# A Mamba-style block with a mixture of LoRA experts on eight cores: the product of y with its gate moves from GpSimd to VectorE in all groups, with another order of calls

## The chip, the cores and the metric

The kernel runs on the 8 cores of one Trainium2 chip. Each core has TensorE (PE in the profile, its weight loads PEld), VectorE (DVE), ScalarE (ACT), GpSimd (POOL) and SyncE (SP, which here only issues DMA). The metric is the device time of the slowest core in microseconds.

## The reference

One adaLN block: modulation rows from c, a layer norm, a state-space layer (SSD) with a gate, and a feed-forward part of a base product and the best two of eight LoRA experts. What the change touches is inside the state-space layer:

```python
proj = input_states @ in_proj_w.T            # gate, xBC, dt
xBC = silu(conv4(xBC) + conv_b)              # -> hs, Bm, Cm, 8 groups
y = ssd(hs, A, Bm, Cm, D, dt, dt_bias)       # y_intra + y_inter + D * x
g = y * silu(gate)
gg = g.reshape(b, l, G, GS)                  # 8 groups of 1024 channels
var = mean(gg * gg, -1)
g = (gg * rsqrt(var + EPS)).reshape(b, l, INTER) * norm_w
return g @ out_w.T
```

Four sequences of 512 tokens and 128 heads of 64 channels in 8 groups are computed. The product y * silu(gate) is the step that moves.

## The kernel before

Each core has 256 tokens of one of the four sequences (2 tiles of 128) and also recomputes the 256 tokens ahead of them, as far as the state needs them. Everything runs over 8 groups g of 1024 channels and the two tiles m of a group; T = 2g + m counts the 16 steps. A step has two halves h of 512 channels (8 heads each).

The projection runs in blocks of 128 channels by 512 tokens, 10 to a group (one of B, one of C, which has 260 columns, and eight of x), five in each step: s = slot0(T) is a step's first, s + 4 its last. A block goes through `project` (TensorE, in fp16 high and low parts, three products each), `tap0` (ScalarE, reads the PSUM bank and writes z), `tap` 1 to 3 (VectorE, bank and z), `tanh` (ScalarE), `conv_out` (VectorE, th and z, both in SBUF), `x_transposes` (TensorE) and `x_evac` (ScalarE) two blocks later (LAG). The weights come in 512 KB pieces: ScalarE makes the high part (`heads_of`, L735) and VectorE the low part (`rest_of`, `split_lo`, L354: wx_lo and wg_lo of 1024 columns, wo_lo of two halves of 512).

For each half of a step GpSimd makes `x_dt` (L1407, on even T xw as well, L1412), `x_rest` (xdt_lo, L1418), `s_rest` (s_lo, L361), `x_times_D` (g_sb = D x, L1432) and `y_sum` (adds yin, L1438), on even T `scale_state` (L1445), and once for each group and half `prefix_x` (L1426). VectorE makes `weigh` (dec times the masked scores, L1081), `y_inter` (yin, L1038), `y_all` (g_sb plus the bank of `intra`, L1058) and `gate` (sg, L1066). Then comes `gate_product` (L368), g_sb = g_sb * sg: on GpSimd through `gated` for T < DVE_LAST = 14, on VectorE for the last two steps. ScalarE squares and sums its result (`squares`), GpSimd makes the factor from it (`rms`), ScalarE applies it (`norm`), and TensorE transposes it (`g_transposes`) and multiplies it with the output weights (`out_product`) in the next step.

Each engine's instructions stand in the order in which its own function `step(T)` calls them, written out by hand; semaphores alone tie the engines together. All buffers are rings of two or three (z 3, th 2, PSUM banks of the projection 3, sg and g_sb 2), so a step that comes late on one engine holds the others back within a block or two.

## Time and profile before

| | us |
|---|---|
| median of 3 runs (705.54 to 728.03) | 711.26 |
| profiled execution, its own time | 709.27 |
| its span on the slowest core, number 1 | 707.6 |
| spans of the eight cores | 695.3 to 707.6 |
| busy: TensorE, VectorE, ScalarE, GpSimd | 619.0, 607.3, 489.2, 403.2 |

The profile is of one execution on the slowest core. Busy time counts the records of instructions; those of TensorE overlap one another, so its busy time is more than the time that it needs. The idle time written beside an instruction is what its engine waited just ahead of it, with the instruction whose semaphore came last. The first 112 us are a prologue (modulation, layer norm, the first 12 blocks), the steps T = 0 to 15 follow to about 672 us, and the feed-forward part ends the program.

### The profile page before, as it was taken

Reading aid. Unit: us, or ns where it says so; the run is one execution under the profiler, and the core shown is the slowest. Engines: PE = TensorE matmul, PEld = TensorE weight load, DVE = VectorE, ACT = ScalarE, POOL = GpSimd, SP = SyncE. Lnnn points to the kernel's source line nnn. Section 1 sums busy time; section 2 is a strip of 40 time slices with the busy share of each in tenths; the row PEclk is TensorE's granted clock in tenths of the full one; section 3 lists DMA queues with packets and bytes.
Section 4 is the critical chain, followed back from the end, with each engine's and each line's share of the span. In section 5 each row is a group of like instructions: output and inputs, shape, how many; then the busy total and the mean of one; then the engine's idle time right before and its main releaser. Section 6 shows DMA issues by size and latency. Waiting matters only on the chain.

```text
span 707.6 us, 9846 instructions; the slowest of 8 cores (695.3 to 707.6 us)
## 1 busy us (share of the span) xinstructions
PE 619.0 (87%) x3268; PEld 305.9 (43%) x3268; DVE 607.3 (86%) x795; ACT 489.2 (69%) x908; POOL 403.2 (57%) x311
## 2 busy tenths in 40 slices
PE   3776988999999999999898998979897989788776
PEld 0333432454444554454444544544454445334333
DVE  3378976899898998999889989998999989947946
ACT  1554674767776796878777887878887878756521
POOL 1000049457683949575866587657866786746421
PEclk9888998878888889999999899999999999888989
DMA  8723334542534133533444243424342424046000
GB/s 249 230 88 97 123 90 149 119 149 90 138 120 153 19 106 131 137 123 94 145 120 149 90 149 120 149 90 150 119 150 90 149 90 149 31 148 160 36 0 31
DMA packets 26212, 83.48 MB, mean 118 GB/s; under 512 B 3121, under 2 KB 3761, under 8 KB 26034
## 3 DMA queue, kind: packets, MB, share of 16 engines
q1 hardware_dynamic: 25314, 82.25, 37.2%
q10 hardware_dynamic: 848, 0.60, 0.3%
q8 instruction: 27, 0.44, 0.3%
q14 instruction: 23, 0.19, 0.1%
HBM read 82.18 MB, written 0.66 MB: 117 GB/s over the span
## 4 chain that ended last, share of the span: by engine, by line
DVE 31%; PE 31%; POOL 15%; issue 12%; ACT 7%; DMA 3%; SPq 0%; ACTq 0%; POOLq 0%; DVEq 0%
DVE z L1006 9%; PE bank L468 7%; DVE wo_lo L354 7%; PE bank L470 6%; PE bank L469 6%; POOL s_lo L361 3%; PE bank L635 3%; DVE z L1024 3%; POOL g_sb L1438 2%; DMA raw<-in_w 2%; POOL g_sb L368 2%; DVE wx_lo L354 2%; DVE wg_lo L354 2%; POOL xdt_lo L1418 2%; POOL xall L1426 2%
## 5 line engine op out<-in xcount | busy, mean ns | idle before, releaser
L1006 DVE SCALAR_TENSOR_TENSOR z<-bank,conv_c,z 128x511 f32<-128x511 f32 (+3 forms) x240 | 171.2, 717 | 17.8 <-ACT z L751 13.9
L468 PE MATMUL bank<-hT_hi,wx_hi 128*128 128x512 f16 (+1 forms) x320 | 124.5, 389 | 4.0 <-DVE z L1006 3.5
L469 PE MATMUL bank<-hT_lo,wx_hi 128*128 128x512 f16 (+1 forms) x320 | 124.2, 388 | 0.0
L470 PE MATMUL bank<-hT_hi,wx_lo 128*128 128x512 f16 (+1 forms) x320 | 123.9, 387 | 0.0
L361 POOL TENSOR_TENSOR s_lo<-dec,s_hi 128x1024 f16<-128x1024 f32 x28 | 64.3, 2297 | 65.2 <-ACT s_hi L839 65.2
L1426 POOL TENSOR_TENSOR xall<-xall,pw 128x512 f32<-128x512 f32 x32 | 41.4, 1313 | 95.9 <-DMA cdec<-cdec_dram 75.9
L760 ACT ACTIVATE th<-z 128x512 f32<-128x512 f32 x80 | 48.5, 606 | 52.7 <-DVE z L1006 52.2
L751 ACT ACTIVATE z<-bank,conv_c 128x512 f32<-128x512 f32 x80 | 59.8, 749 | 35.2 <-PE bank L470 34.9
L822 ACT ACTIVATE dec<-dec,cols 128x128 f32<-128x128 f32 x256 | 77.8, 388 | 0.0
L354 DVE SCALAR_TENSOR_TENSOR wo_lo<-raw,nw,wo_hi 128x512 f16<-128x512 f32 x64 | 74.3, 1200 | 0.0
L1418 POOL TENSOR_TENSOR xdt_lo<-xdt,xdt_hi 128x512 f16<-128x512 f32 x32 | 47.0, 1469 | 30.9 <-ACT xdt_hi L847 30.9
L1024 DVE SCALAR_TENSOR_TENSOR z<-th,z 128x512 f32<-128x512 f32 x64 | 63.1, 985 | 0.1
L496 PE MATMUL bank<-ident,z 128*128 128x128 f32 x256 | 42.5, 293 | 22.4 <-DVE z L1024 9.4
L354 DVE SCALAR_TENSOR_TENSOR wx_lo<-raw,wx_hi 128x1024 f16<-128x1024 f32 x40 | 54.3, 1361 | 6.1 <-ACT wx_hi L735 6.1
L1438 POOL TENSOR_TENSOR g_sb<-g_sb,yin 128x512 f32<-128x512 f32 x32 | 49.1, 1536 | 16.7 <-DVE yin L1038 15.5
L468 PE MATMUL bank<-wo_hi,gT_hi 128*128 128x512 f16 x128 | 51.8, 405 | 7.6 <-DVE wo_lo L354 6.2
L782 ACT ACTIVATE xall<-bank 128x512 f32<-128x512 f32 x64 | 37.7, 588 | 29.4 <-PE bank L496 29.2
L468 PEld LDWEIGHTS bank<-hT_hi,wx_hi 128*128 128x128 f16 x320 | 32.6, 102 | 48.5 <-issue 17.5
L368 POOL TENSOR_TENSOR g_sb<-g_sb,sg 128x512 f32<-128x512 f32 x28 | 50.3, 1798 | 5.2 <-DVE sg L1066 5.2
L468 PE MATMUL bank<-wg_hi,hT_hi 128*128 128x512 f16 x128 | 52.5, 410 | 0.0
L735 ACT ACTIVATE wx_hi<-raw 128x1024 f16<-128x1024 f32 x40 | 41.9, 1051 | 14.9 <-DMA raw<-in_w 14.7
L469 PE MATMUL bank<-wg_lo,hT_hi 128*128 128x512 f16 x128 | 51.9, 406 | 0.0
(193 smaller groups left out, 1465.9 us busy)
## 6 DMA issues: line engine op xcount, KB each, us to landing
raw<-in_w SPq DMA_DIRECT2D x104, 512.0 KB, 8.0
dec<-cum_dram SPq DMA_DIRECT2D x32, 512.0 KB, 5.8
wo_hi<-in_wmod SPq DMA_DIRECT2D x6, 512.0 KB, 9.0
wo_lo<-in_wmod SPq DMA_DIRECT2D x6, 512.0 KB, 7.8
xall<-in_x SPq DMA_DIRECT2D x4, 256.0 KB, 4.6
wg_hi<-in_wb SPq DMA_DIRECT2D x1, 1024.0 KB, 8.9
...
```

The source lines that it names most:

```text
L354: ins = V.scalar_tensor_tensor(lo, r, scale, hi, op0=ALU.mult, op1=ALU.subtract)
L361: e.tensor_tensor(s_lo[:, h, :], dec[:, h, :], s_hi[:, h, :], ALU.subtract).then_inc(slo_done, 1)
L368: e.tensor_tensor(gh, gh, sg[:, h, :], ALU.mult).then_inc(gm_done, 1)
L468: mm(out_ap, ah, bh, start=(k == 0), stop=False)
L469: mm(out_ap, ah, bl, start=False, stop=False)
L470: last = mm(out_ap, al, bh, start=False, stop=(k == n_k - 1))
L751: A(z[:, n % 3, 0:w], proj[pos % NPB][:, 0:w], ACT.Identity, bias=conv_b(g, j), scale=conv_w(g, j, 3)).then_inc(tap0_done, 1)
L822: r = A(dec[:, h, k * P:(k + 1) * P], dec[:, h, k * P:(k + 1) * P], ACT.Relu, bias=minus_cum[:, k:k + 1])
L1006: V.scalar_tensor_tensor(z[:, n % 3, s:w], proj[pos % NPB][:, 0:w - s], conv_w(g, j, 3 - s), z[:, n % 3, s:w], op0=ALU.mult, op1=ALU.add). ...
L1024: V.scalar_tensor_tensor(dst, th[:, n % 2, lo:w], 1.0, z[:, n % 3, lo:w], op0=ALU.add, op1=ALU.mult).then_inc(xc_done, 1)
L1418: G.tensor_tensor(xdt_lo[:, h, :], xdt[:, h, :], xdt_hi[:, h, :], ALU.subtract).then_inc(xlo_done, 1)
L1438: G.tensor_tensor(gh, gh, yin[:, h, :], ALU.add).then_inc(ysum_done, 1)
```

## The change

`gate_product` is called by VectorE in every step, right behind `gate(T, 0)` for the first half and, for the second, some way behind `gate(T, 1)`, just ahead of `conv_out(s + 3)`. GpSimd's `gated` is gone. Beside that, calls stand in another order on TensorE, ScalarE, VectorE and GpSimd, and GpSimd's x_times_D has two waits of its own. The arithmetic is the same.

```diff
 TensorE, step(T)
                 project(s)
-                x_transposes(s - LAG)
                 inter(T, 0)
                 intra(T, 0)
+                x_transposes(s - LAG)
                 gate(T, 0)
...
                 project(s + 1)
+                x_transposes(s + 1 - LAG)
-                project(s + 2)
                 if m == 0:
                     g_transposes(T - 1, 0)
+                project(s + 2)
                 inter(T, 1)
+                x_transposes(s + 2 - LAG)
                 if m == 1:
                     g_transposes(T - 1, 0)
-                x_transposes(s + 1 - LAG)
-                x_transposes(s + 2 - LAG)
                 intra(T, 1)
 ScalarE, step(T)
                 tap0(s)
+                x_evac(s - LAG)
                 squares(T - 1, 1)
-                x_evac(s - LAG)
...
+                gT_head(T - 1, 1)
                 x_head(T + 1, 0)
                 heads_of(3)
-                heads_of(4)
-                gT_head(T - 1, 1)
+                tanh(s + 2)
                 squares(T, 0)
                 gate_tanh(T, 1)
-                tanh(s + 2)
+                heads_of(4)
                 tap0(s + 3)
...
+                tap0(s + 4)
                 x_evac(s + 4 - LAG)
-                tap0(s + 4)
 VectorE, step(T)
                 gate(T, 0)
+                gate_product(dve, V, T, 0)
+                if T >= DVE_LAST:
+                    scores_rest(dve, V, T, 1)
+                mask_scores(T + 1)
                 if m == 0:
                     prefix_state(g, 1)
...
                 tap(s + 2, 2)
-                y_all(T, 1)
                 weigh(T + 1, 0)
...
                 conv_out(s + 2)
+                y_all(T, 1)
                 gate(T, 1)
-                if T >= DVE_LAST:
-                    gate_product(dve, V, T, 1)
...
-                if T == 0:
-                    late_modulation()
+                gate_product(dve, V, T, 1)
                 conv_out(s + 3)
                 rest_of(5)
                 rest_of(6)
...
+                if T == 0:
+                    late_modulation()
 GpSimd
             def x_times_D(T, h):
+                if T == 1:
+                    pool.wait_ge(modcol_done, 4)
+                pool.wait_ge(tx_free, last_x(T // MT, h) + 1)
                 wait_pos(pool, tg_done, 2 * (T - 2) + h + 1)
...
-            def gated(T, h):
-                if T < DVE_LAST:
-                    gate_product(pool, G, T, h)
...
                 x_dt(T, 1)
+                x_times_D(T, 0)
                 rms(T - 1)
-                x_times_D(T, 0)
                 y_sum(T, 0)
+                x_times_D(T, 1)
                 scale_state(T, 0)
-                x_times_D(T, 1)
...
+                x_dt(T + 1, 0)
+                x_rest(T, 1)
+                s_rest(T, 1)
                 if m == 1:
                     prefix_x(g + 1, 0)
-                x_rest(T, 1)
-                s_rest(T, 1)
-                x_dt(T + 1, 0)
-                gated(T, 0)
                 y_sum(T, 1)
                 scale_state(T, 1)
                 x_rest(T + 1, 0)
                 s_rest(T + 1, 0)
-                gated(T, 1)
```

The queues at the places that matter, step 7 to 8. VectorE around the gate of the first half of step 8, before (z<-th is conv_out, sg the gate, state<-bank prefix_state, sc mask_scores):

```order
L1058 SCALAR_TENSOR_TENSOR g_sb<-bank,g_sb 128x512
L1024 SCALAR_TENSOR_TENSOR z<-th,z 128x512
L1066 SCALAR_TENSOR_TENSOR sg<-thg,bank 128x512
L1044 COPY state<-bank 128x512
L1073 TENSOR_TENSOR sc<-bank,tri 128x128
L1006 SCALAR_TENSOR_TENSOR z<-bank,conv_c,z 128x511
```

and now:

```order
L1058 SCALAR_TENSOR_TENSOR g_sb<-bank,g_sb 128x512
L1024 SCALAR_TENSOR_TENSOR z<-th,z 128x512
L1066 SCALAR_TENSOR_TENSOR sg<-thg,bank 128x512
L368 TENSOR_TENSOR g_sb<-g_sb,sg 128x512
L1073 TENSOR_TENSOR sc<-bank,tri 128x128
L1044 COPY state<-bank 128x512
L1006 SCALAR_TENSOR_TENSOR z<-bank,conv_c,z 128x511
```

The product of the first half stands right behind the gate, and mask_scores ahead of prefix_state.

VectorE at the end of step 7, before (BT<-th is conv_out of the B block, acc the accumulation of the output):

```order
L354 SCALAR_TENSOR_TENSOR wx_lo<-raw,wx_hi 128x1024
L1044 COPY state<-bank 128x512
L1024 SCALAR_TENSOR_TENSOR BT<-th,z 128x512
L354 SCALAR_TENSOR_TENSOR wx_lo<-raw,wx_hi 128x1024
L1092 SCALAR_TENSOR_TENSOR acc<-bank,acc 128x512
L1006 SCALAR_TENSOR_TENSOR z<-bank,conv_c,z 128x259
```

and now:

```order
L354 SCALAR_TENSOR_TENSOR wx_lo<-raw,wx_hi 128x1024
L1044 COPY state<-bank 128x512
L368 TENSOR_TENSOR g_sb<-g_sb,sg 128x512
L1024 SCALAR_TENSOR_TENSOR BT<-th,z 128x512
L354 SCALAR_TENSOR_TENSOR wx_lo<-raw,wx_hi 128x1024
L1092 SCALAR_TENSOR_TENSOR acc<-bank,acc 128x512
L1006 SCALAR_TENSOR_TENSOR z<-bank,conv_c,z 128x259
```

The product of the second half stands between prefix_state and conv_out.

GpSimd from the end of step 7 into step 8, before:

```order
L368 TENSOR_TENSOR g_sb<-g_sb,sg 128x512
L1426 TENSOR_TENSOR xall<-xall,pw 128x512 x2
L1407 TENSOR_TENSOR xdt<-xall,cols 128x512
L1412 TENSOR_TENSOR xw<-xdt,cols 128x512
L1460 TENSOR_TENSOR rs_tmp<-sumsq 128x1
L1462 TENSOR_SCALAR rs_tmp<-rs_tmp 128x1
L1466 TENSOR_TENSOR rstd<-rs_tmp,neghalf 128x1
L1432 TENSOR_TENSOR g_sb<-xall,dcol 128x512
L1438 TENSOR_TENSOR g_sb<-g_sb,yin 128x512
L1445 TENSOR_TENSOR state<-state,cdec 128x512
L1432 TENSOR_TENSOR g_sb<-xall,dcol 128x512
L1418 TENSOR_TENSOR xdt_lo<-xdt,xdt_hi 128x512
```

and now, from the prefix_x on:

```order
L1425 TENSOR_TENSOR xall<-xall,pw 128x512 x2
L1406 TENSOR_TENSOR xdt<-xall,cols 128x512
L1411 TENSOR_TENSOR xw<-xdt,cols 128x512
L1433 TENSOR_TENSOR g_sb<-xall,dcol 128x512
L1457 TENSOR_TENSOR rs_tmp<-sumsq 128x1
L1459 TENSOR_SCALAR rs_tmp<-rs_tmp 128x1
L1463 TENSOR_TENSOR rstd<-rs_tmp,neghalf 128x1
L1439 TENSOR_TENSOR g_sb<-g_sb,yin 128x512
L1433 TENSOR_TENSOR g_sb<-xall,dcol 128x512
L1446 TENSOR_TENSOR state<-state,cdec 128x512
L1406 TENSOR_TENSOR xdt<-xall,cols 128x512
L1417 TENSOR_TENSOR xdt_lo<-xdt,xdt_hi 128x512
```

The product ahead of prefix_x (xall<-xall,pw) is gone, D x (g_sb<-xall,dcol) stands ahead of rms (rs_tmp, rstd), and xdt of the next tile ahead of xdt_lo.

ScalarE at the end of step 7 (dec is the decay of the next tile, xall<-bank x_evac, z<-bank tap0), before:

```order
L822 ACTIVATE dec<-dec,cols 128x128 x8
L830 ACTIVATE dec<-dec 128x1024
L782 ACTIVATE xall<-bank 128x4x128
L751 ACTIVATE z<-bank,conv_c 128x260
L751 ACTIVATE z<-bank,conv_c 128x512
L807 ACTIVATE junk,sumsq<-g_sb 128x512
L782 ACTIVATE Btok<-bank 128x512
```

and now:

```order
L822 ACTIVATE dec<-dec,cols 128x128 x8
L830 ACTIVATE dec<-dec 128x1024
L751 ACTIVATE z<-bank,conv_c 128x260
L782 ACTIVATE xall<-bank 128x4x128
L751 ACTIVATE z<-bank,conv_c 128x512
L782 ACTIVATE Btok<-bank 128x512
L807 ACTIVATE junk,sumsq<-g_sb 128x512
```

tap0 of the last block (260 columns) stands ahead of the x_evac, and x_evac of the B block (Btok) ahead of the squares.

## Rows read from the trace of the kernel before

**Rows 1.** The page, part 1: busy us, share of the span, instructions of each engine.

```profile
PE 619.0 (87%) x3268; PEld 305.9 (43%) x3268; DVE 607.3 (86%) x795; ACT 489.2 (69%) x908; POOL 403.2 (57%) x311
```

**Rows 2.** Busy time by stretch: two pairs of steps; PEclk is the granted clock.

```profile
188.00:263.00 75.00, 74.22 (x380) 37.12 (x379) 69.12 (x84) 56.55 (x106) 50.21 (x38) 0.81 0.37 114
412.50:485.40 72.90, 66.28 (x390) 34.28 (x389) 69.66 (x85) 58.14 (x109) 52.27 (x39) 0.98 0.37 125
```

**Rows 3.** Timeline of VectorE, steps 8 and 9: start, duration; in brackets idle before.

```profile
412.97 2.19 DVE L1006 SCALAR_TENSOR_TENSOR z<-bank,conv_c,z 128x259 f32<-128x259 f32 x4 [0.58 <-ACT z L751]
...
422.14 0.69 DVE L1058 SCALAR_TENSOR_TENSOR g_sb<-bank,g_sb 128x512 f32<-128x512 f32 x1 [1.24 <-POOL g_sb L1438]
...
433.77 0.69 DVE L1058 SCALAR_TENSOR_TENSOR g_sb<-bank,g_sb 128x512 f32<-128x512 f32 x1 [0.58 <-POOL g_sb L1438]
```

**Rows 4.** Timeline of VectorE, steps 7 and 8: instructions with both inputs in SBUF.

```profile
398.04 1.40 DVE L354 SCALAR_TENSOR_TENSOR wo_lo<-raw,nw,wo_hi 128x512 f16<-128x512 f32 x2
...
404.33 0.68 DVE L1024 SCALAR_TENSOR_TENSOR z<-th,z 128x512 f32<-128x512 f32 x1
...
409.49 1.17 DVE L1024 SCALAR_TENSOR_TENSOR BT<-th,z 128x512 f32<-128x512 f32 x1
410.58 1.21 DVE L354 SCALAR_TENSOR_TENSOR wx_lo<-raw,wx_hi 128x1024 f16<-128x1024 f32 x1
```

**Rows 5.** VectorE grouped by line and shape, 115 to 632 us: busy us, mean ns.

```profile
L354 DVE SCALAR_TENSOR_TENSOR wo_lo<-raw,nw,wo_hi 128x512 f16<-128x512 f32 x56 | 66.8, 1232 | 0.0
L1024 DVE SCALAR_TENSOR_TENSOR z<-th,z 128x512 f32<-128x512 f32 x56 | 57.0, 1017 | 0.1
...
L1006 DVE SCALAR_TENSOR_TENSOR z<-bank,conv_c,z 128x510 f32<-128x510 f32 x61 | 45.2, 742 | 0.7
L354 DVE SCALAR_TENSOR_TENSOR wx_lo<-raw,wx_hi 128x1024 f16<-128x1024 f32 x32 | 44.7, 1398 | 6.1 <-ACT wx_hi L735 6.1
L354 DVE SCALAR_TENSOR_TENSOR wg_lo<-raw,wg_hi 128x1024 f16<-128x1024 f32 x28 | 44.6, 1593 | 0.0
L1081 DVE TENSOR_TENSOR dec<-dec,sc 128x1024 f32<-128x1024 f32 x28 | 37.5, 1340 | 0.0
```

**Rows 6.** Timeline of VectorE, step 14: its own products and the rows behind.

```profile
640.34 1.64 DVE L368 TENSOR_TENSOR g_sb<-g_sb,sg 128x512 f32<-128x512 f32 x1
641.91 0.28 DVE L1073 TENSOR_TENSOR sc<-bank,tri 128x128 f32<-128x128 f32 x1
...
649.42 0.69 DVE L368 TENSOR_TENSOR g_sb<-g_sb,sg 128x512 f32<-128x512 f32 x1
650.03 0.68 DVE L1051 TENSOR_TENSOR state<-state,bank 128x512 f32<-128x512 f32 x1
```

**Rows 7.** GpSimd: the products' group on the page, part 5, and its timeline.

```profile
L368 POOL TENSOR_TENSOR g_sb<-g_sb,sg 128x512 f32<-128x512 f32 x28 | 50.3, 1798 | 5.2 <-DVE sg L1066 5.2
...
394.14 1.27 POOL L368 TENSOR_TENSOR g_sb<-g_sb,sg 128x512 f32<-128x512 f32 x1
...
407.83 2.28 POOL L368 TENSOR_TENSOR g_sb<-g_sb,sg 128x512 f32<-128x512 f32 x1
412.55 2.04 POOL L1426 TENSOR_TENSOR xall<-xall,pw 128x512 f32<-128x512 f32 x2 [2.45 <-ACT xall L782]
...
419.90 2.14 POOL L1438 TENSOR_TENSOR g_sb<-g_sb,yin 128x512 f32<-128x512 f32 x1
...
440.79 2.13 POOL L361 TENSOR_TENSOR s_lo<-dec,s_hi 128x1024 f16<-128x1024 f32 x1 [4.03 <-ACT s_hi L839]
```

**Rows 8.** Timeline of ScalarE, end of step 7.

```profile
411.90 0.58 ACT L782 ACTIVATE xall<-bank 128x512 f32<-128x512 f32 x1
412.37 1.43 ACT L751 ACTIVATE z<-bank,conv_c 128x260 f32<-128x260 f32 x2
```

**Rows 9.** Timeline of VectorE, step 0: start of late_modulation.

```profile
143.69 0.17 DVE L1100 COPY mod_sb<-bank 128x8 f32<-128x8 f32 x1 [0.78 <-PE bank L642]
```

More of the change, by code:

```diff
@@ L862, in step @@
                 tap0(s)
+                x_evac(s - LAG)
                 squares(T - 1, 1)
-                x_evac(s - LAG)
                 tanh(s - 1)
+                if T == 0:
+                    copy_row(4)
                 heads_of(0)
                 x_head(T, 1)
-                if T == 0:
-                    copy_row(4)
+                tanh(s)
                 gate_tanh(T, 0)
-                tanh(s)
                 s_head(T, 1)
@@ L879, in step @@
                 tanh(s + 1)
-                if T == 0:
-                    copy_row(5)
                 heads_of(2)
@@ L885, in step @@
                 x_evac(s + 2 - LAG)
+                gT_head(T - 1, 1)
                 x_head(T + 1, 0)
                 heads_of(3)
-                heads_of(4)
-                gT_head(T - 1, 1)
+                if T == 0:
+                    copy_row(5)
+                tanh(s + 2)
                 squares(T, 0)
                 gate_tanh(T, 1)
-                tanh(s + 2)
+                heads_of(4)
                 tap0(s + 3)
@@ L1169, in step @@
                 gate(T, 0)
+                gate_product(dve, V, T, 0)
+                if T >= DVE_LAST:
+                    scores_rest(dve, V, T, 1)
+                mask_scores(T + 1)
                 if m == 0:
                     prefix_state(g, 1)
-                if T >= DVE_LAST:
-                    scores_rest(dve, V, T, 1)
-                    gate_product(dve, V, T, 0)
-                mask_scores(T + 1)
                 tap(s + 1, 1)
@@ L1193, in step @@
                 conv_out(s + 2)
+                y_all(T, 1)
                 gate(T, 1)
-                if T >= DVE_LAST:
-                    gate_product(dve, V, T, 1)
                 tap(s + 3, 1)
@@ L1206, in step @@
                     scores_rest(dve, V, T + 1, 0)
-                if T == 0:
-                    late_modulation()
+                gate_product(dve, V, T, 1)
                 conv_out(s + 3)
@@ L1211, in step @@
                 rest_of(6)
-                if T == 1:
-                    dve.wait_ge(gate_st, 16)
                 if T == NT - 1:
@@ L1217, in step @@
                         mixed_so_far(i)
+                if T == 0:
+                    late_modulation()
+                if T == 1:
+                    dve.wait_ge(gate_st, 16)
                 if T - 1 < NT - MT:
@@ L1429, in x_times_D @@
             def x_times_D(T, h):
+                if T == 1:
+                    pool.wait_ge(modcol_done, 4)
+                pool.wait_ge(tx_free, last_x(T // MT, h) + 1)
                 wait_pos(pool, tg_done, 2 * (T - 2) + h + 1)
@@ L1473, in step @@
                 x_dt(T, 1)
+                x_times_D(T, 0)
                 rms(T - 1)
-                x_times_D(T, 0)
                 y_sum(T, 0)
+                x_times_D(T, 1)
                 scale_state(T, 0)
-                x_times_D(T, 1)
-                if T == 1:
-                    pool.wait_ge(modcol_done, 4)
+                x_dt(T + 1, 0)
+                x_rest(T, 1)
+                s_rest(T, 1)
                 if m == 1:
                     prefix_x(g + 1, 0)
-                x_rest(T, 1)
-                s_rest(T, 1)
-                x_dt(T + 1, 0)
-                gated(T, 0)
                 y_sum(T, 1)
```

## The prediction

> **What bounds the kernel now.** I read the page's busy table first [rows 1]: TensorE has 619.0 us of work records and VectorE 607.3 us in a span of 707.6 us. That is too close to decide by, and TensorE's records overlap one another, so I went to stretches. Two steps T (an even one and an odd one) take 72 to 75 us together; there are seven such pairs between about 115 and 632 us. The stretch view of two of them [rows 2] shows two kinds. In the pair from 188 us TensorE is busy 74.2 of 75.0 us at a granted clock of 0.81, so TensorE is the bound there. In the pair from 412.5 us TensorE is busy 66.3 of 72.9 us at 0.98, and VectorE 69.7 of 72.9 us: VectorE is the bound, with 3.2 us idle. The timeline of VectorE says what most of these are [rows 3]: 0.58 us before the taps at 412.97 (ScalarE's tap0 is late), 1.24 us before y_all(T,0) at 422.14 and 0.58 us before y_all(T,1) at 433.77 (GpSimd's y_sum is late). So the question is how much the change puts into a queue that is full, and how much it takes out of it.
>
> The second thing to see is that VectorE's records hold waiting. An instruction of VectorE with both inputs in SBUF is longer while GpSimd works. Unblocked, conv_out takes 0.68 us, two halves of wo_lo 1.40 (0.68 to 0.70 each), and wx_lo, as every instruction of 1024 columns, 1.21 [rows 4]. Over the seven pairs wo_lo takes 1.232 on average, conv_out 1.017, wx_lo 1.398, wg_lo 1.593 and weigh 1.340 us [rows 5]. Counts times stretch: 56 x 0.55 = 30.9, 56 x 0.34 = 18.9, 32 x 0.19 = 6.0, 28 x 0.38 = 10.7 and 28 x 0.13 = 3.6, together 70.1 us in 200 instructions: 0.35 us each, 10.0 us in a pair. Taps of 510 columns, one input of which is in PSUM, show none of it: 0.742 us on average [rows 5], with GpSimd busy or not.
>
> **The change, part by part. Added to VectorE:** 28 products (4 of the 32 are there already). The nearest rows are those four, of which two are shown [rows 6]. Three take 0.68 to 0.69 us and hold the queue 0.61 us (649.42 to 650.03); one, met by a GpSimd instruction, lasts 1.64 and holds it 1.57 us (640.34 to 641.91). These are the ends: 28 x 0.61 = 17 us and 28 x 1.57 = 44 us. The four run at the end of the program, where GpSimd has less to do, so I take the queue time plus the mean stretch of the loop: 0.60 + 0.35 = 0.95 us, 28 x 0.95 = **+26.6 us**. Nothing covers it in a pair like that from 412.5 us.
>
> **Removed from GpSimd:** 28 products of 1.798 us on average, 50.3 of its 403.2 us [rows 1, 7], 12.5%. If VectorE's stretch goes with GpSimd's load, 12.5% of 70.1 us go: **-8.8 us**. The bounds: nothing, if other GpSimd instructions move up into the place of the products, and twice that, since the product meets VectorE where it is dense; one such meeting is in the rows, BT at 409.49, which lasts 1.17 us beside the product begun at 407.83 [rows 4, 7]. I take the middle, as no row favours an end.
>
> The Trainium skill (SBUF — State Buffer, "SBUF: two separate sides") says that VectorE instructions with two SBUF inputs and GpSimd instructions hold one pair of ports as an exclusive lock for the whole instruction. The trace agrees: the 1.17 us of BT are the rest of the product's record and then 0.5 to 0.6 us of its own.
>
> **Waits that go.** y_all(T,1) now stands behind weigh and conv_out, just ahead of the gate, and GpSimd has no product ahead of y_sum(T,1): its 0.58 us go. tap0(s+4) stands ahead of the last x_evac on ScalarE, so the 0.58 us before the taps at 412.97 go too [rows 3, 8]. 7 x 1.16 = **-8.1 us**; at most all idle, 7 x 3.2 = 22 us, at least nothing.
>
> **A wait that grows.** The same move delays that x_evac by tap0(s+4), some 0.5 us of the 1.43 that the two tap0 take together [rows 8]. Behind x_evac hangs GpSimd's longest unbroken run: it waits 2.45 us for it, starts prefix_x at 412.55 [rows 7], and comes to y_sum(T,0), behind prefix_x, x_dt, rms and x_times_D, at 419.90, to end it at 422.04 [rows 7]; VectorE's y_all(T,0) waits for just that [rows 3]. The product that GpSimd loses lies ahead of the 2.45 us wait, so its absence doesn't start the run earlier. 7 x 0.5 = **+3.5 us** (between 0 and 7).
>
> **Moves with one answer, at nothing.** On ScalarE tanh(s+2), squares and gate_tanh(T,1) go ahead of heads_of(4); s_hi of the next tile comes about 1 us later, and GpSimd's s_lo with it, ahead of which GpSimd sits idle 4.03 us [rows 7]. gT_head(T-1,1) goes ahead of x_head(T+1,0), whose reader on GpSimd is not waited for either. rms goes behind x_times_D, with the same sum ahead of y_sum. x_dt(T+1,0) goes ahead of x_rest(T,1) and makes s_lo(T,1), and so intra(T,1), about 1 us later; y_all(T,1), which needs it, is itself several us later. On TensorE intra goes ahead of x_transposes, and g_transposes ahead of project(s+2), which can cost it the end of norm; TensorE has 6.6 us free in the pair [rows 2], and if that cover were gone the two would cost about 1 us in a step. GpSimd's two new waits are for signals it has waited for already, and SyncE's queue is the same. late_modulation (T = 0) goes behind three other instructions, and the 0.78 us ahead of it go [rows 9]: **-0.8 us**. In the pair from 188 us TensorE is the bound, so its share of the terms above, (26.6 - 8.8 - 8.1 + 3.5) / 7 = 1.9 us, is hidden: **-1.9 us**.
>
> **The sum:** 26.6 - 8.8 - 8.1 + 3.5 - 0.8 - 1.9 = +10.5 us. The profiled execution's own time is 709.27 us (its span of 707.6 and 1.7 around it), so 719.8 us. It lies 2.0 us below the median of the runs, 711.26 us, less than these runs differ among themselves. The forecast is 720 us, 1.2% above that median. A measurement of this kernel can tell about 2%, 14.2 us, from no change: the bounds are 697.0 and 725.5 us.
>
> **Rivals.**
> 1. *The products are blocked (slower).* The first product of a step stands right behind the gate, where GpSimd works without a pause after 412.55 [rows 7]. If each waits as the one at 640.34 did, they cost 44.0 us, and with the other terms (-16.1) the change costs 27.9 us: 737 us. For it: the one product of four that met such a run of GpSimd. Against it: the three others, and the second product of a step, near which GpSimd has its 4.03 us of idle. It passes 725.5 from 1.15 us per product (28 x 1.15 = 32.2).
> 2. *The order frees more than it adds (faster).* Products at 0.61 us (17.1), a stretch shorter by a quarter (2.5 us a pair, 17.5) and all 22 us of idle gone give -22 us, 687 us. A part of it as a mechanism: each product held what VectorE and GpSimd contend for about 1.27 us on GpSimd when unblocked (394.14) [rows 7] and holds it 0.60 us on VectorE; if that were the bound, 28 x 0.67 = 19 us would go, 690 us. Against it: GpSimd sits idle 2.45 and 4.03 us at a stretch [rows 7], which the engine that is always next at a full resource would not do.
> 3. *Something else sets the pace (no change).* If TensorE, at 87% busy, set it in all pairs as it does from 188 us, the added work would be hidden and the time stay at 709 us. Against it: 3.2 us of idle on VectorE against TensorE's 6.6 in the pair from 412.5 us [rows 2].
>
> In the words of the Trainium skill's same section, rival 2 is a bound by the shared pair of ports; the row of GpSimd's 4.03 us idle speaks against it.
>
> **How the numbers follow.** My sum with its unknown terms near their middles, 711 to 725 us: 0.50. Rival 1: 0.20. Rival 3: 0.15. Rival 2: 0.12. The last 0.03 lie between rival 2 and no change. So faster by over 2% has 0.12, slower 0.20, and within 2% 0.68. The range goes up into rival 1, to 733 us (1.42 us per product), and down past rival 3 to 698 us; some 0.12 lie below it and 0.08 above.
>
> **What the profile would show.** 32 products on VectorE of 0.9 to 1.0 us on average; conv_out down from 1.017 to about 0.97 us and wo_lo from 1.232 to 1.17; a wait of y_all for GpSimd once in a pair, of 1.5 to 2 us, and none ahead of the taps of 259 columns; VectorE over 97% busy in a pair, the pair about 74.5 us long, and GpSimd near 350 us in all. "Nothing covers it" is wrong if the pairs keep their length with VectorE's idle as it is; the stretch term, if conv_out or wo_lo lose over 0.15 us; the wait that grows, if y_all(T,0) waits for nothing. The likeliest way to be wrong is the stretch: some 34 instructions of a pair can meet GpSimd's better or worse by 2 us in another order, and no row of the kernel before shows that order.

## The result and the profile after

The changed kernel takes 749.65 us (median of four runs, 749.13 to 775.81), the kernel before 711.38 us on the same chip (705.54 to 728.03). The ratio is 1.056, with a 95% interval of 1.048 to 1.065: **slower by 5.6%**, where 720 us and a range of 698 to 733 were forecast. In a part of the executions of every kernel the cores of a die show a lower granted clock and the time is some per cent longer; medians and ranges here include them, ratios leave them out.

The page's first part, after, answers to [rows 1]:

```profile
PE 607.2 (81%) x3268; PEld 302.4 (40%) x3268; DVE 629.2 (84%) x823; ACT 489.8 (66%) x908; POOL 358.7 (48%) x283
```

VectorE has 28 more instructions and 21.9 us more busy time, GpSimd 44.5 us less. The span grew by 39.7 us, so busy time explains little more than half of it at most. The pair that answers to the second of [rows 2] (stretch view, core 1, granted clock third from the end):

```profile
429.96:508.27 78.31, 68.32 (x389) 35.28 (x388) 72.50 (x90) 58.34 (x109) 45.67 (x35) 0.93 0.37 116
```

VectorE is busy 72.50 of 78.31 us: it now idles 5.8 us where it idled 3.2. Its groups between 115 and 668 us answer to [rows 5]:

```profile
L354 DVE SCALAR_TENSOR_TENSOR wo_lo<-raw,nw,wo_hi 128x512 f16<-128x512 f32 x56 | 62.9, 1161 | 0.0
L1024 DVE SCALAR_TENSOR_TENSOR z<-th,z 128x512 f32<-128x512 f32 x56 | 57.8, 1033 | 0.2 <-ACT th L760 0.2
L354 DVE SCALAR_TENSOR_TENSOR wx_lo<-raw,wx_hi 128x1024 f16<-128x1024 f32 x32 | 45.5, 1423 | 6.2 <-ACT wx_hi L735 6.2
...
L1081 DVE TENSOR_TENSOR dec<-dec,sc 128x1024 f32<-128x1024 f32 x28 | 44.6, 1594 | 0.0
L354 DVE SCALAR_TENSOR_TENSOR wg_lo<-raw,wg_hi 128x1024 f16<-128x1024 f32 x28 | 44.4, 1585 | 0.0
L368 DVE TENSOR_TENSOR g_sb<-g_sb,sg 128x512 f32<-128x512 f32 x28 | 22.6, 807 | 1.5
```

The product (L368) takes 0.807 us on average, less than the 0.95 forecast. weigh (dec) went from 1.340 to 1.594 us, and the halves of wo_lo from 1.232 to 1.161. The idle time is the larger news. VectorE from 425 to 515 us, its products and every wait over 0.3 us:

```profile
435.74 1.21 DVE L354 SCALAR_TENSOR_TENSOR wx_lo<-raw,wx_hi 128x1024 f16<-128x1024 f32 x1
438.98 0.69 DVE L1058 SCALAR_TENSOR_TENSOR g_sb<-bank,g_sb 128x512 f32<-128x512 f32 x1 [2.03 <-POOL g_sb L1439]
...
462.26 0.93 DVE L368 TENSOR_TENSOR g_sb<-g_sb,sg 128x512 f32<-128x512 f32 x1
...
479.80 0.86 DVE L368 TENSOR_TENSOR g_sb<-g_sb,sg 128x512 f32<-128x512 f32 x1
480.58 0.28 DVE L1073 TENSOR_TENSOR sc<-bank,tri 128x128 f32<-128x128 f32 x1
...
487.37 0.69 DVE L1038 TENSOR_TENSOR yin<-bank,cols 128x512 f32<-128x512 f32 x1 [1.29 <-PE bank L544]
488.87 0.69 DVE L1031 TENSOR_TENSOR gT_lo<-bank,gT_hi 128x512 f16<-128x512 f32 x1 [0.81 <-ACT gT_hi L791]
...
491.28 0.75 DVE L1006 SCALAR_TENSOR_TENSOR z<-bank,conv_c,z 128x511 f32<-128x511 f32 x1 [1.12 <-ACT z L751]
...
502.52 2.29 DVE L354 SCALAR_TENSOR_TENSOR wx_lo<-raw,wx_hi 128x1024 f16<-128x1024 f32 x1
```

The wait for GpSimd at 438.98 is the one the prediction named. The three in the odd step, 3.2 us together, are not in the kernel before, where yin at the same place follows the taps at once:

```profile
467.45 0.68 DVE L1038 TENSOR_TENSOR yin<-bank,cols 128x512 f32<-128x512 f32 x1
```

The three lead to TensorE, whose timeline around 481 us shows where they begin:

```profile
475.28 0.38 PE L470 MATMUL bank<-hT_hi,wx_lo 128*128 128x512 f16 x1
481.00 1.09 PE L496 MATMUL bank<-ident,z 128*128 128x128 f32 x4 [5.35 <-DVE sc L1073]
481.88 0.63 PE L468 MATMUL bank<-hT_hi,wx_hi 128*128 128x512 f16 x1
482.31 0.63 PE L469 MATMUL bank<-hT_lo,wx_hi 128*128 128x512 f16 x1
...
485.30 0.53 PE L470 MATMUL bank<-hT_hi,wx_lo 128*128 128x512 f16 x1
485.66 0.38 PE L468 MATMUL bank<-hT_hi,wx_hi 128*128 128x512 f16 x1
485.88 0.38 PE L469 MATMUL bank<-hT_lo,wx_hi 128*128 128x512 f16 x1
486.09 0.38 PE L470 MATMUL bank<-hT_hi,wx_lo 128*128 128x512 f16 x1
486.31 1.02 PE L544 MATMUL bank<-state,CT 128*128 128x512 f32 x2
```

x_transposes(s + 1 - LAG) writes into the bank that scores(T + 1) filled, and VectorE's mask_scores (sc, 480.58) empties that bank behind the gate and now behind the new product. Before, the call stood behind project(s + 2) and inter(T, 1), so by then the bank was nearly free (waits of 2.5 us at most, below). Now it stands ahead of them, and TensorE stops for 5.35 us with both queued behind it. Then comes a second price. The 512-column matmuls of project(s + 2) start 0.43 us apart until 485.30 and 0.21 to 0.22 apart after that. The stretches behind the wait show why, first of after (core 1), then of before (core 3) at the same place in two pairs:

```profile
402.87:406.87 4.00, 4.00 (x12) 2.01 (x13) 4.00 (x4) 2.88 (x9) 4.00 (x3) 0.50 0.00 1
481.00:485.00 4.00, 4.00 (x12) 2.01 (x13) 4.00 (x4) 2.87 (x9) 4.00 (x3) 0.50 0.02 5
```

```profile
304.18:308.18 4.00, 3.04 (x37) 2.01 (x38) 4.00 (x3) 3.34 (x10) 3.86 (x4) 1.00 0.21 47
449.99:453.99 4.00, 3.04 (x37) 2.02 (x38) 4.00 (x3) 3.33 (x10) 3.86 (x4) 1.00 0.20 53
```

Granted clock 0.50 is the lower level, 1.2 GHz. It reads 0.50 behind all seven of these waits of after (5.1 to 7.4 us long), and 1.00 in five of the seven places of before (core 3), where TensorE waits 0.45 to 0.97 us; in the other two, with 1.6 and 2.0 us, it reads 0.82 and 0.83. The eight intervals from 481.88 to 485.30 take 3.42 us instead of 8 x 0.215 = 1.72, so inter(T, 1) ends about 1.7 us later, and VectorE's yin waits 1.29 us for it. The waits by pair of engines (total, times, longest; core 1), after and before:

```profile
PE bank L496 <- DVE sc L1073: 43.6, 7, 7.4
ACT gT_hi L791 <- PE bank L519: 39.0, 13, 7.8
DVE yin L1038 <- PE bank L544: 12.1, 8, 2.2
```

```profile
ACT gT_hi L791 <- PE bank L519: 7.1, 5, 2.6
PE bank L496 <- DVE sc L1073: 5.2, 5, 2.5
```

**How the span adds up.** GpSimd's second xw of the second and of the last pair, on core 3 of before and then of after, marks six pairs:

```profile
185.56 1.84 POOL L1412 TENSOR_TENSOR xw<-xdt,cols 128x512 f32<-128x512 f32 x1
...
619.35 1.04 POOL L1412 TENSOR_TENSOR xw<-xdt,cols 128x512 f32<-128x512 f32 x1
```

```profile
194.78 1.84 POOL L1411 TENSOR_TENSOR xw<-xdt,cols 128x512 f32<-128x512 f32 x1
...
664.58 1.04 POOL L1411 TENSOR_TENSOR xw<-xdt,cols 128x512 f32<-128x512 f32 x1
```

433.8 us became 469.8: 72.3 and 78.3 us a pair, **6.0 us more in each**. With 9.2 us up to the first mark (7.2 of them in the first pair) and 3.8 behind the last, core 3 went from 695.3 to 744.3 us, +49.0. The slowest core, which is the metric, grew by 39.7 only, since core 1 of before ran at a mean clock of 0.908 and took 707.6 us; those of after lie within 4 us of each other.

### The profile page after: what moved, and what is told of

Same layout as the page of the kernel before. It is cut to its first block, busy times and chain, and to the rows that moved or that the text cites. A ratio compares the mean times of both kernels' runs of the same rounds, so it can differ in the third digit from the quotient of the medians.

```text
span 747.3 us, 9875 instructions; the slowest of 8 cores (743.3 to 747.3 us)
## 1 busy us (share of the span) xinstructions
PE 607.2 (81%) x3268; PEld 302.4 (40%) x3268; DVE 629.2 (84%) x823; ACT 489.8 (66%) x908; POOL 358.7 (48%) x283
## 4 chain that ended last, share of the span: by engine, by line
DVE 40%; PE 21%; issue 15%; POOL 11%; ACT 10%; DMA 2%; SPq 0%; ACTq 0%; DVEq 0%; POOLq 0%
DVE z L1006 11%; DVE z L1024 5%; PE bank L468 4%; PE bank L469 4%; DVE wg_lo L354 4%; PE bank L470 4%; DVE wo_lo L354 4%; POOL s_lo L361 2%; DVE g_sb L368 2%; PE bank L635 2%; DVE wx_lo L354 2%; POOL xall L1425 2%; PE bank L496 2%; DVE dec L1081 2%; ACT z L751 2%
## 5 line engine op out<-in xcount | busy, mean ns | idle before, releaser
L1006 DVE SCALAR_TENSOR_TENSOR z<-bank,conv_c,z 128x511 f32<-128x511 f32 (+3 forms) x240 | 170.5, 715 | 14.8 <-ACT z L751 11.5
L468 PE MATMUL bank<-hT_hi,wx_hi 128*128 128x512 f16 (+1 forms) x320 | 126.4, 395 | 8.1 <-DVE z L1006 4.3
L469 PE MATMUL bank<-hT_lo,wx_hi 128*128 128x512 f16 (+1 forms) x320 | 125.8, 393 | 0.0
L361 POOL TENSOR_TENSOR s_lo<-dec,s_hi 128x1024 f16<-128x1024 f32 x28 | 69.1, 2466 | 81.0 <-ACT s_hi L839 81.0
L751 ACT ACTIVATE z<-bank,conv_c 128x512 f32<-128x512 f32 x80 | 59.6, 745 | 28.2 <-PE bank L470 27.5
L354 DVE SCALAR_TENSOR_TENSOR wo_lo<-raw,nw,wo_hi 128x512 f16<-128x512 f32 x64 | 70.2, 1136 | 0.5 <-ACT wo_hi L735 0.5
L1417 POOL TENSOR_TENSOR xdt_lo<-xdt,xdt_hi 128x512 f16<-128x512 f32 x32 | 45.3, 1416 | 52.4 <-ACT xdt_hi L847 52.4
L1439 POOL TENSOR_TENSOR g_sb<-g_sb,yin 128x512 f32<-128x512 f32 x32 | 41.1, 1283 | 43.9 <-DVE yin L1038 43.8
L496 PEld LDWEIGHTS bank<-ident,z 128*128 128x128 f32 x256 | 32.7, 150 | 72.3 <-issue 55.3
L1081 DVE TENSOR_TENSOR dec<-dec,sc 128x1024 f32<-128x1024 f32 x32 | 51.8, 1620 | 4.3 <-ACT dec L830 4.3
L468 PE MATMUL bank<-wg_hi,hT_hi 128*128 128x512 f16 x128 | 50.7, 396 | 0.0
L469 PE MATMUL bank<-wo_lo,gT_hi 128*128 128x512 f16 x128 | 50.5, 395 | 0.0
```

What stands on the lines that cost most here:

```text
L354: ins = V.scalar_tensor_tensor(lo, r, scale, hi, op0=ALU.mult, op1=ALU.subtract)
L361: e.tensor_tensor(s_lo[:, h, :], dec[:, h, :], s_hi[:, h, :], ALU.subtract).then_inc(slo_done, 1)
L468: mm(out_ap, ah, bh, start=(k == 0), stop=False)
L469: mm(out_ap, ah, bl, start=False, stop=False)
L496: r = tr(xbank[:, i * P:(i + 1) * P], src[:, t * P:(t + 1) * P], ident[:])
L751: A(z[:, n % 3, 0:w], proj[pos % NPB][:, 0:w], ACT.Identity, bias=conv_b(g, j), scale=conv_w(g, j, 3)).then_inc(tap0_done, 1)
```

## The ledger of a pair, and the theories

Each kernel's pair was split in the same way, as a mean over three pairs in a row on one core or two. *Idle* is VectorE's. *Stretch* is what its instructions without a PSUM input last beyond columns/960 + 0.065 us each, plus 0.085 once per record: the 0.68 us of 512 columns and the 1.21 us of 1024 in [rows 4] fit that, the two halves of wo_lo there (1.40 us) lie 0.12 us above it. *Rest* is what is left: the instructions themselves. On the chips of these runs some cores were granted less clock (0.84 to 0.89), so pairs are taken from cores at 0.91 or more (order alone: 0.90). On cores with less clock a pair of several kernels is 1 to 2 us longer (up to 77.3 us with the products only, at 0.893). Pairs of one kernel on one core differ by 1 us as well, at times by 2, those of the order alone by up to 5, so a few tenths in this table say nothing.

| kernel | pair us | idle | stretch | rest |
|---|---|---|---|---|
| before | 72.5 | 2.7 | 10.2 | 59.6 |
| after | 78.5 | 5.0 | 11.2 | 62.3 |
| x_transposes back | 76.1 | 2.1 | 11.8 | 62.2 |
| products only | 75.0 | 2.0 | 10.6 | 62.3 |
| order only | 79.2 | 6.2 | 13.0 | 60.0 |
| x_transposes early | 74.3 | 4.8 | 9.7 | 59.8 |
| y_all late | 72.9 | 1.8 | 11.5 | 59.6 |
| odd product | 73.6 | 2.5 | 10.8 | 60.2 |
| GpSimd back | 77.5 | 2.0 | 13.2 | 62.3 |
| ScalarE back | 74.8 | 2.6 | 9.9 | 62.3 |
| small product | 71.8 | 2.8 | 9.3 | 59.7 |
| GpSimd order | 74.2 | 2.6 | 12.0 | 59.6 |
| ScalarE order | 76.8 | 1.6 | 12.9 | 62.3 |
| tanh back | 76.0 | 2.3 | 11.5 | 62.3 |

After less before, +6.0 us: +2.7 of work (four products at 0.60 us; the rest is mostly two pauses of 0.18 us between the gate and the product right behind it), +2.3 of idle, +1.0 of stretch, of which 0.5 is the products' own. The main theory, before any experiment: the moved x_transposes costs the idle, and the products cost their own time. The rivals: the products cost it all, blocked by GpSimd; or another moved call (ScalarE's, GpSimd's) does. The runs below test these.

## The experiments

**1. after, x_transposes back.**

```diff
                 project(s + 1)
-                x_transposes(s + 1 - LAG)
...
                 inter(T, 1)
+                x_transposes(s + 1 - LAG)
                 x_transposes(s + 2 - LAG)
```

> The changed kernel with one call moved back: TensorE's x_transposes(s + 1 - LAG) again behind project(s + 2) and inter(T, 1). Theory A (TensorE, standing at this call in odd steps until VectorE's mask_scores frees the bank, holds back inter(T, 1), the gate's and the next blocks' products, and VectorE then waits for them 3.2 us in each pair of steps): the 5.35 us wait of TensorE before the transposes falls below 1 us, VectorE's 1.29, 0.81 and 1.12 us of idle in the odd step go, a pair falls from 78.3 to about 75 us, and the time from 750 to about 728 us. Theory B (VectorE's queue is the bound, the 28 products and the stretch of its two-input instructions are the whole loss, and TensorE's wait is covered): 745 to 750 us.

Measured: 741.4 us (740.0 to 744.5) against 720.0 of before (706.7 to 744.7), ratio 1.043 (1.029 to 1.057). The pair is 76.1 us, 2.4 shorter, and all three waits of the odd step are gone; VectorE, core 1, shows one wait over 0.3 us from 395 to 475 us:

```profile
429.52 0.69 DVE L1058 SCALAR_TENSOR_TENSOR g_sb<-bank,g_sb 128x512 f32<-128x512 f32 x1 [2.03 <-POOL g_sb L1439]
```

Idle fell by 2.9 us and stretch rose by 0.6. The call is a real cause, but not the whole: 3.6 us of a pair's 6.0 stay, and the time is far above the 728 us expected. The cores differ: the two at 0.93 span 726 and 728 us, the six at 0.85 span 737 to 743.

**2. before, products only.** All products on VectorE at their new places; nothing else moved.

```diff
                 gate(T, 0)
+                gate_product(dve, V, T, 0)
...
+                gate_product(dve, V, T, 1)
                 if T == 0:
                     late_modulation()
...
-                gated(T, 0)
-                gated(T, 1)
```

> The kernel before with nothing but the products moved: all 32 on VectorE, at the places of the changed kernel (behind gate(T, 0), and ahead of conv_out(s + 3)); every other call as before. Theory A (the new order costs the larger part): the pair costs only the products, 4 x 0.75 us, less what waits of 0.58 us they fill: 0 to 2.5 us a pair, 711 to 729 us, with no long wait of TensorE. Theory B (the products themselves with their stretch cost it): 740 us or more.

Measured: 731.9 us (724.7 to 735.8), ratio 1.027 (0.987 to 1.068). The interval also allows no change at all, so the pair decides. It is 75.0 us, +2.5: work +2.7, stretch +0.4, idle -0.7. The products' mean is 0.819 us (slowest core, number 6):

```profile
L368 DVE TENSOR_TENSOR g_sb<-g_sb,sg 128x512 f32<-128x512 f32 x28 | 22.9, 819 | 1.5
```

So the first rival, blocked products at 1.57 us, is out. Of the stretch of 10.6 us, 0.5 is the products' own; the other instructions keep 10.1 of their 10.2. Products alone account for 2.5 of the 6.0 us; the order takes the rest.

**3. after, order only.** The changed order with the products left on GpSimd.

```diff
                 gate(T, 0)
-                gate_product(dve, V, T, 0)
                 if T >= DVE_LAST:
+                    gate_product(dve, V, T, 0)
...
-                gate_product(dve, V, T, 1)
+                if T >= DVE_LAST:
+                    gate_product(dve, V, T, 1)
...
+                gated(T, 0)
                 y_sum(T, 1)
...
                 s_rest(T + 1, 0)
+                gated(T, 1)
```

> The changed kernel's order of calls with the products of steps 0 to 13 on GpSimd again, where the kernel before had them (ahead of y_sum(T, 1) and at the end of the step). Theory A: TensorE waits at x_transposes(s + 1 - LAG) some 4.5 to 5.5 us in each odd step as well, and the time is 725 to 738 us, well above that of before. Theory B: about that of before, 705 to 715 us.

Measured: 750.1 us (749.6 to 752.0), ratio 1.055 (1.041 to 1.069), as slow as the whole change without a product moved, and above what either theory gave. The three pairs of the ledger (core 7) make 79.2 us with 6.2 us of idle, and TensorE waits 32.1 us for sc, seven times. Single pairs go from 74.9 to 81.6 us, the mean over the last four pairs of all cores is 78.3: the new order costs about 6 to 7 us a pair when the products stay on GpSimd, against 3.5 when they don't. Its price and the products' don't add.

**4. before, x_transposes early.** That one call moved, as the change moves it.

```diff
                 project(s + 1)
+                x_transposes(s + 1 - LAG)
...
-                x_transposes(s + 1 - LAG)
                 x_transposes(s + 2 - LAG)
```

> The kernel before with one call moved: x_transposes(s + 1 - LAG) on TensorE right behind project(s + 1). Theory A: TensorE waits for mask_scores 4 to 5 us in each odd step with project(s + 2) and inter(T, 1) behind it; VectorE waits 2 to 3.5 us more in a pair: 726 to 736 us. Theory B: no change, 705 to 715 us.

Measured: 727.3 us (724.0 to 742.7) against 720.0. The pair is 74.3 us, +1.8, and its idle +2.1. The waits on core 1 (first two rows) and the stretch behind one of them (third) show the mechanism of after in a kernel where nothing else differs:

```profile
PE bank L496 <- DVE sc L1073: 32.5, 7, 5.5
...
ACT gT_hi L791 <- PE bank L519: 26.6, 11, 3.4
```

```profile
457.69:461.69 4.00, 4.00 (x12) 2.01 (x13) 4.00 (x3) 2.88 (x9) 3.86 (x4) 0.50 0.13 55
```

Waits of 4.3 to 5.5 us, and the clock at 0.50 to 0.63 behind each. Shown both ways: +1.8 alone, -2.4 in reverse.

**5. before, y_all late.** y_all(T, 1) behind conv_out.

```diff
-                y_all(T, 1)
                 weigh(T + 1, 0)
...
                 conv_out(s + 2)
+                y_all(T, 1)
                 gate(T, 1)
```

> The kernel before with one call moved: VectorE's y_all(T, 1) behind conv_out(s + 2), ahead of gate(T, 1). Theory D (this part of the order is sound): the 0.58 us wait of y_all(T, 1) goes and nothing takes its place, 0.5 us a pair, 3 to 4 us below the kernel before. Rival (the queue behind it turns the gain into another wait or into stretch): no change, or up to 4 us more.

Measured: 727.4 us (721.7 to 729.2) against 720.1 (712.7 to 731.4), no gain. The pair is 72.9 us: idle -0.9, stretch +1.3. The 0.58 us wait that goes comes back, since the instructions ahead now meet GpSimd elsewhere: on core 4 wx_lo from 1.382 to 1.557 us, weigh from 1.378 to 1.638.

**6. before, odd product.** Experiment 5 and the second product of odd steps on VectorE: one per pair.

```diff
+                if m == 1 and T < DVE_LAST:
+                    gate_product(dve, V, T, 1)
...
-                gated(T, 1)
+                if m == 0:
+                    gated(T, 1)
```

> The kernel of e6 with one product in four on VectorE: that of the second half in odd steps, ahead of conv_out(s + 3), where VectorE waited 0.58 us for ScalarE a little later and where GpSimd's product stretched BT to 1.17 us. Theory E (a product costs nothing where it fills a wait): 0.66 us added, 0.58 of wait and 0.49 of stretch gone, 5 to 7 us below the kernel before. Rival (each product costs its 0.66 us and its stretch wherever it stands): 1 to 3 us above e6.

Measured: 725.5 us (724.8 to 727.9) against 720.1, no gain. The pair is 73.5 to 74.0 us, 0.6 to 1.1 more than in experiment 5. The product's 0.6 us of work stay: the stretch falls by 0.7 us and the idle time rises by 0.7.

**7. x_transposes back, GpSimd back.** x_rest, s_rest and prefix_x ahead of x_dt again.

```diff
-                x_dt(T + 1, 0)
+                if m == 1:
+                    prefix_x(g + 1, 0)
                 x_rest(T, 1)
                 s_rest(T, 1)
-                if m == 1:
-                    prefix_x(g + 1, 0)
+                x_dt(T + 1, 0)
```

> The kernel of e1 with GpSimd's x_rest(T, 1), s_rest(T, 1) again ahead of x_dt(T + 1, 0), prefix_x ahead of them on odd steps. Theory C: TensorE's 2.7 us wait for s_lo in the even step falls to 1.5 to 2 us, but VectorE doesn't wait for it, so the pair stays at 76.4 us within 0.4. Rival (GpSimd's order is the second cost): a pair of about 75.2 us, 8 us under e1.

Measured: 744.6 us (741.3 to 750.6), ratio 1.037 (1.016 to 1.058). The pair is 77.5 us, 1.4 more than in experiment 1, all of it stretch (wg_lo from about 1.58 us to 1.83). GpSimd's new order is right for the rest of the new order.

**8. x_transposes back, ScalarE back.** ScalarE's whole order of before. The diff shows its second half; besides, x_evac(s - LAG) goes behind squares(T - 1, 1) again, gT_head(T - 1, 1) behind heads_of(4), and tanh(s) behind gate_tanh(T, 0). That last exchange belongs to the change, though neither its diff above nor the prediction shows it.

```diff
-                tanh(s + 2)
+                heads_of(4)
                 squares(T, 0)
                 gate_tanh(T, 1)
-                heads_of(4)
+                tanh(s + 2)
...
-                tap0(s + 4)
                 x_evac(s + 4 - LAG)
+                tap0(s + 4)
```

> The kernel of e1 with ScalarE's step in the order of the kernel before (tap0 and x_evac, tanh, squares, the high parts and x_head at their old places). Theory C (ScalarE's new order is the second cost: s_hi comes over 1 us later, so that GpSimd's s_lo meets VectorE's wx_lo and wg_lo of the same step, whose rows of 2.30 and 2.05 us stood at 1.22 and 1.81 before; and the later x_evac makes y_all(T,0) wait 2.03 us): stretch down from 12.2 to about 11, y_all's wait to 1.2 to 1.5 us, 0.6 us of idle back ahead of the taps of 259 columns, a pair from 76.4 to about 75.2 us, the time some 8 us under e1. Rival (GpSimd's order is the second cost, x_dt ahead of x_rest and s_rest): no change against e1.

Measured: 742.8 us (730.1 to 745.2), ratio 1.029 (1.004 to 1.054); core 1, at clock 0.934, spans 713.3 us where experiment 1's core at 0.937 has 726.3. The pair is 74.8 us, 1.3 less than in experiment 1 (stretch -1.9, idle +0.5) and nearly that with the products alone. GpSimd's s_lo is over before VectorE comes to wx_lo; in after (last row of the first fence) it starts 0.9 us ahead of the wx_lo at 502.52, which lasts 2.29:

```profile
402.59 2.13 POOL L361 TENSOR_TENSOR s_lo<-dec,s_hi 128x1024 f16<-128x1024 f32 x1 [5.20 <-ACT s_hi L839]
...
501.60 2.13 POOL L361 TENSOR_TENSOR s_lo<-dec,s_hi 128x1024 f16<-128x1024 f32 x1 [6.68 <-ACT s_hi L839]
```

```profile
404.99 1.22 DVE L354 SCALAR_TENSOR_TENSOR wx_lo<-raw,wx_hi 128x1024 f16<-128x1024 f32 x1
...
419.31 0.69 DVE L1058 SCALAR_TENSOR_TENSOR g_sb<-bank,g_sb 128x512 f32<-128x512 f32 x1 [2.03 <-POOL g_sb L1439]
```

The second row of the last fence matters too: tap0 is behind x_evac again, and y_all(T, 0) still waits 2.03 us.

**9. before, small product.** GpSimd's products cut to 8 columns.

```diff
-                    gate_product(pool, G, T, h)
+                    gh = g_sb[:, T % 2, h * CH:h * CH + 8]
+                    G.tensor_tensor(gh, gh, sg[:, h, 0:8], ALU.mult)
```

> The kernel before with GpSimd's products of steps 0 to 13 cut to 8 of 512 columns, so that most of y is not multiplied with its gate: left out is the work itself. It measures what VectorE gains when GpSimd loses it. Theory F (stretch follows GpSimd's load, as predicted): stretch from 10.2 to 9.0 us a pair or less, the pair 71.2 us. Theory G (it is set by where the instructions meet): stretch stays within 0.5 us of 10.2 and the pair at 72 to 72.5 us.

Measured: 703.9 us (700.4 and 707.4) against 709.7. The pair is 71.8 us, 0.7 less than before, and the stretch is 9.3 on core 2 and 9.4 as a mean of all cores, where before has 10.2 in both. GpSimd is busy 47 us of a pair in place of 53. This lies between the two theories: with 12% of GpSimd's busy time, 0.8 us or 8% of the stretch goes. Two of these products on GpSimd's timeline, core 2:

```profile
393.92 1.21 POOL L1456 TENSOR_TENSOR g_sb<-g_sb,sg 128x8 f32<-128x8 f32 x1
...
427.95 0.20 POOL L1456 TENSOR_TENSOR g_sb<-g_sb,sg 128x8 f32<-128x8 f32 x1
```

VectorE at the first of them:

```profile
393.84 1.22 DVE L354 SCALAR_TENSOR_TENSOR wx_lo<-raw,wx_hi 128x1024 f16<-128x1024 f32 x1
...
395.57 0.68 DVE L1024 SCALAR_TENSOR_TENSOR BT<-th,z 128x512 f32<-128x512 f32 x1
```

The same eight columns take 0.20 us beside a tap of VectorE, which reads PSUM, and 1.21 us when they come 0.08 us behind the start of wx_lo, whose end they share. That is the exclusive lock on the shared ports of the Trainium skill (SBUF — State Buffer, "SBUF: two separate sides"), which one instruction keeps to its end: what an instruction loses goes by what it meets, not by its own size. VectorE's BT (last row), 1.17 us beside the whole product in before, is free here.

**10. before, GpSimd order.** GpSimd's order of after, its products kept.

```diff
                 x_dt(T, 1)
+                x_times_D(T, 0)
                 rms(T - 1)
-                x_times_D(T, 0)
                 y_sum(T, 0)
+                x_times_D(T, 1)
                 scale_state(T, 0)
-                x_times_D(T, 1)
+                x_dt(T + 1, 0)
+                x_rest(T, 1)
+                s_rest(T, 1)
                 if m == 1:
                     prefix_x(g + 1, 0)
-                x_rest(T, 1)
-                s_rest(T, 1)
-                x_dt(T + 1, 0)
                 gated(T, 0)
```

> The kernel before with GpSimd's step in the order of the changed kernel (x_times_D ahead of rms, x_dt(T + 1) ahead of x_rest and s_rest, prefix_x behind them), the products kept on GpSimd ahead of y_sum(T, 1) and at the step's end. Going back to the old order cost e8 1.5 us a pair against e1. If that holds here: a pair of 71 to 72 us against 72.5, the time 3 to 10 us below the kernel before. Rival (the order helps only where the product is gone): 72.5 us or more, no change.

Measured: 722.0 us (719.6 to 722.8) against 709.7, ratio 1.019 (1.013 to 1.026). The pair is 74.2 us: +1.7, all of it stretch (on core 3 wg_lo from 1.50 to 1.78 us). Alone it costs; in experiment 7 taking it away costs as well.

**11. products only, ScalarE order.** Experiment 2 with ScalarE's order of after (the reverse of experiment 8's diff).

> The kernel of e2 (products on VectorE, all else as before) with ScalarE's step in the order of the changed kernel. If ScalarE's order costs what e9 gave back: stretch from 10.9 to about 12 us, a pair of 76 us against 74.9. Rival (it cost only together with TensorE's or GpSimd's order): 74.9 us within 0.4.

Measured: 732.1 us in one run against 709.7. The pair is 76.8 us, +1.8 over experiment 2: stretch +2.3 and idle -0.4 (wx_lo from 1.384 to 1.629 us, wg_lo from 1.709 to 1.968). With experiment 8 (-1.3) ScalarE's order is shown both ways.

**12. x_transposes back, tanh back.** Only heads_of(4) goes back ahead of squares and tanh(s + 2).

```diff
-                tanh(s + 2)
+                heads_of(4)
                 squares(T, 0)
                 gate_tanh(T, 1)
-                heads_of(4)
+                tanh(s + 2)
```

> The kernel of e1 with two calls of ScalarE exchanged back: heads_of(4) ahead of squares(T, 0) and gate_tanh(T, 1), tanh(s + 2) behind them. Theory H (of ScalarE's new order it is this place that costs: tanh(s + 2) waits for VectorE's taps with 2 us of work behind it, which makes s_hi and so GpSimd's s_lo late, so that s_lo meets wx_lo): wx_lo at the place of the 2.30 us row back to about 1.2 us, stretch about 11 and the pair 74.8 to 75.3 us, as in e9. Rival (another of the moved calls of ScalarE costs it: x_evac behind tap0, or gT_head ahead of x_head): the pair stays at 76 us.

Measured: 743.7 us (739.9 to 748.5) against 715.3 in one run of before. The pair is 76.0 us, as in experiment 1. VectorE, core 3:

```profile
489.49 1.22 DVE L354 SCALAR_TENSOR_TENSOR wx_lo<-raw,wx_hi 128x1024 f16<-128x1024 f32 x1
...
500.18 2.06 DVE L354 SCALAR_TENSOR_TENSOR wx_lo<-raw,wx_hi 128x1024 f16<-128x1024 f32 x1
...
504.54 0.69 DVE L1058 SCALAR_TENSOR_TENSOR g_sb<-bank,g_sb 128x512 f32<-128x512 f32 x1 [2.30 <-POOL g_sb L1439]
```

The first wx_lo is free again, as this theory wanted. The microsecond turns up at another wx_lo and in y_all's wait. ScalarE's cost goes only with its whole order.

**What follows from all twelve.** One path through the ledger leads from 72.5 us to 75.0 (products, experiment 2), 74.8 (all moves but ScalarE's and TensorE's one call, experiment 8), 76.1 (ScalarE's order, experiment 1) and 78.5 (TensorE's moved call). So a pair's 6.0 us are the products (+2.5), TensorE's call (+2.4) and ScalarE's order (+1.3), and about nothing (-0.2) for the orders of GpSimd and VectorE and TensorE's two other moves together. The ratios to before, from three chips, stand in the same order, 1.027, 1.029, 1.043 and 1.056, though their intervals overlap. Experiments 3, 7 and 10 show that the parts don't add in every order. None of the versions tried beats the kernel before; experiment 9 leaves out work.

## Why the prediction was wrong, step by step

- **The failed step is "Moves with one answer, at nothing".** It listed TensorE's moves as intra ahead of x_transposes and g_transposes ahead of project(s + 2), at about 1 us in a step at worst, covered by TensorE's 6.6 us free. It never spoke of the third, x_transposes(s + 1 - LAG) ahead of project(s + 2) and inter(T, 1). What that call waits for, and what is queued behind it, was not asked: TensorE waits 5.1 to 7.4 us at it in every pair. The free time was no cover: it is spent in one place, and what follows runs at half clock. Price: 2.4 us a pair, 7 x 2.4 = 17 us.
- **The same step put ScalarE's moves at nothing**: s_hi "about 1 us later", into GpSimd's idle time. The shift was real; but s_lo then starts 0.9 us ahead of wx_lo instead of being over by then, and wx_lo lasts 2.29 us. Price of ScalarE's order: 1.3 to 1.8 us a pair, about 11 us.
- **Products**: 0.95 us each forecast, 0.807 measured; by the ledger a product costs about 0.68 us of work and 0.12 of its own stretch, so that the term of +26.6 is 28 x 0.80 = +22.4. The mechanism held and the size was under the forecast.
- **Stretch relief, -8.8** (1.26 us a pair): didn't come. The stretch of a pair grew from 10.2 to 11.2 us, 0.5 of it in the products. BT did lose it, 1.17 us [rows 4] to a mean of 0.678, and wo_lo went to 1.161 (1.17 forecast), but conv_out stayed (1.017 to 1.033; 0.97 forecast) and weigh rose. The step's condition ("if VectorE's stretch goes with GpSimd's load") holds in part. With the order as it was, two thirds of the relief came in experiment 9 (-0.8 us, GpSimd's busy time 12% down) and next to none in experiment 2 (-0.1 without the products, GpSimd's busy time 14% down). And a new order alone, at the same load, added 1.8 us on GpSimd (experiment 10) and 2.3 on ScalarE (experiment 11). The text's own warning, that another order can shift it by 2 us, was nearer than the term.
- **Waits that go, -8.1**: none is left ahead of the 259-column taps nor of y_all(T, 1), as forecast, but the gain is not there. Experiment 5 shows such a wait turn into stretch: -0.9 and +1.3 us.
- **The wait that grows**: 2.03 us against 1.74 forecast, once a pair. The cause given is not borne out: with tap0 back behind x_evac it is 2.03 still (experiment 8). From the 259-column taps to y_all(T, 0) it takes 9.17 us before [rows 3], 9.02 after (429.96 to 438.98) and 9.11 in experiment 8. So GpSimd's run seems to set that length, and VectorE, whose wx_lo in front takes 1.21 us where it took 2.06, reaches the wait earlier. The wait took the place of stretch.
- **late_modulation**: its 0.78 us wait [rows 9] is gone, as forecast. That is at a place where the first pair as a whole became 7.2 us longer.
- **"TensorE is the bound from 188 us", -1.9**: true of cores 0 and 1 of before, at a clock of 0.81 there. The others had 0.98 or more in that stretch, and the pairs of core 3 took 70.6 to 74.2 us throughout. This hid not 1.9 but about 9 us of the difference in the metric (49.0 on core 3, 39.7 between slowest cores).
- **VectorE over 97% busy, the pair 74.5 us**: 92.6% and 78.3. GpSimd's total, near 350 us, is 358.7.
- **Rivals**: the first had the nearest number, 737 us, for a reason that the products' 0.807 us refute. The second fell with the products' work uncovered, the third with the pair's growth. The slower outcome came from a mechanism that had no rival.

What stays open: why GpSimd's order costs 1.7 us in one setting and saves 1.4 in another (where x_times_D kept its new place) is only argued from which instructions meet; no run isolates a single meeting. How much of TensorE's 2.4 us is the wait and how much the half clock was not separated. Which of ScalarE's moves costs its 1.3 us is open too: experiment 12 only shows that it isn't heads_of(4) and tanh(s + 2) alone. VectorE's mask_scores ahead of prefix_state and TensorE's two other moves were never run alone.
